# Gated delta rule: the 16 by 16 base solve as two 8 by 8 solves and a corner

### What is the reference?

```python
M = -jnp.tril(jnp.einsum('bhnik,bhnjk->bhnij', k_beta, k) * decay, k=-1)
T = solve_triangular(eye - M, jnp.broadcast_to(eye, M.shape), lower=True)
v_new = jnp.einsum('bhnij,bhnjd->bhnid', T, v_beta)
...
return x + attn(layernorm(x)) + ffn(layernorm(x))
```

### Which lines change?

The solved matrix of a 16 by 16 block has two 8 by 8 blocks on its diagonal. These are now solved together, seven rows with both blocks in one operation (`g=2`). The corner block is then made by two products of 8 by 8 matrices, each one multiplication over 8 x 8 x 8 elements and one sum over the last axis. The intermediate matrix `corner` and the products `corner_prod` lie in free parts of `front`.

```diff
-        Tprod = piece(9, 1)
+        row_prod = piece(9, 1)[:, 64:256]
+        corner = piece(9, 1)[:, 0:64].rearrange("p (c x) -> p c x", x=8)
+        corner_prod = piece(10, 2).rearrange("p (c x j) -> p c x j", x=8, j=8)
...
+        def two_of_8(at):
+            return front[:, at * 256:at * 256 + 272].rearrange("p (g x) -> p g x", g=2)[:, :, 0:128]\
+                .rearrange("p g (c j) -> p g c j", j=SB)[:, :, :, 0:8]
+
+        P8, M8 = two_of_8(8), two_of_8(7)
...
             def solve_rows(a, z):
 
                 for i in range(a, z):
-                    prod = Tprod[:, 0:i * i].rearrange("p (c j) -> p c j", j=i)
-                    after_own(tt(prod, Pb[:, 0:i, 0:i], blkT[:, i, 0:i].unsqueeze(1).broadcast_to([P, i, i]), ALU.mult))
-                    after_own(dve.tensor_reduce(Pb[:, 0:i, i], prod, AX.X, ALU.add))
+                    prod = row_prod[:, 0:2 * i * i].rearrange("p (g c j) -> p g c j", g=2, j=i)
+                    after_own(tt(prod, P8[:, :, 0:i, 0:i], M8[:, :, i, 0:i].unsqueeze(2).broadcast_to([P, 2, i, i]), ALU.mult))
+                    after_own(dve.tensor_reduce(P8[:, :, 0:i, i], prod, AX.X, ALU.add))
+
+            def solve_corner(part):
+
+                if part == 0:
+                    after_own(tt(corner_prod, Pb[:, 0:8, 0:8].unsqueeze(2).broadcast_to([P, 8, 8, 8]),
+                                 blkT[:, 8:16, 0:8].unsqueeze(1).broadcast_to([P, 8, 8, 8]), ALU.mult))
+                    after_own(dve.tensor_reduce(corner, corner_prod, AX.X, ALU.add))
+                else:
+                    after_own(tt(corner_prod, corner.unsqueeze(2).broadcast_to([P, 8, 8, 8]),
+                                 Pb[:, 8:16, 8:16].rearrange("p x y -> p y x").unsqueeze(1).broadcast_to([P, 8, 8, 8]), ALU.mult))
+                    after_own(dve.tensor_reduce(Pb[:, 0:8, 8:16], corner_prod, AX.X, ALU.add))
...
-                if SOLVE <= s < SOLVE + SB - 1:
+                if SOLVE <= s < SOLVE + 7:
                     solve_rows(s - SOLVE + 1, s - SOLVE + 2)
-                if s == SOLVE + SB - 1:
+                if SOLVE + 7 <= s < SOLVE + 9:
+                    solve_corner(s - SOLVE - 7)
+                if s == SOLVE + 9:
                     solve_end()
...
                 if middle:
-                    solve_rows(8, 12 if ahead else 10)
+                    solve_corner(0)
                 if scan:
                     for b in range(B):
                         residuals(h, 3, b)
                 if middle:
-                    solve_rows(12 if ahead else 10, SB)
+                    solve_corner(1)
                     solve_end()
```

### Where does the old version spend its time?

One profiled execution on the slowest core, in us unless ns is written; L12 is line 12 of the kernel. 1 busy time (PEld: TensorE's weight loads), 2 busy tenths in 40 slices (PEclk: granted clock), 3 DMA queues, 4 the chain that ended last, 5 costly groups with the idle time before them and its releaser, 6 DMA issues.

```text
span 1542.9 us, 29091 instructions
## 1 busy us (share of the span) xinstructions
PE 1508.1 (98%) x10826; PEld 1061.0 (69%) x10826; DVE 1089.5 (71%) x2403; ACT 818.1 (53%) x1744; POOL 450.5 (29%) x295
## 2 busy tenths in 40 slices
PE   6999999999998999899999999999999999999988
PEld 4666666767656775667767767767767767667667
DVE  5364545465366435588888888888888888888875
ACT  3444445344423334675675665665665665665652
POOL 1000000006024003343543542542642642641611
PEclk9999999999999999999999999999999999999999
DMA  4343443223144433414424424334424334334311
GB/s 136 99 150 96 157 126 107 64 62 130 51 131 128 121 115 115 105 54 122 108 60 121 106 64 121 99 71 120 103 67 119 92 79 119 92 79 117 85 33 35
DMA packets 235850, 152.60 MB, mean 99 GB/s; under 512 B 162176, under 2 KB 205184, under 8 KB 235712
## 3 DMA queue, kind: packets, MB, share of 16 engines
q1 hardware_dynamic: 232640, 142.35, 33.7%
q0 software_dynamic: 3072, 8.39, 1.7%
HBM read 102.72 MB, written 43.78 MB: 95 GB/s over the span
## 4 chain that ended last, share of the span: by engine, by line
PE 92%; DVE 3%; issue 2%; POOL 1%; DMA 1%; ACT 1%; SPq 0%; POOLq 0%; DVEq 0%; ACTq 0%
PE ps L982 7%; PE ps L844 7%; PE ps L605 7%; PE ps L865 7%; PE ps L700 4%; PE ps L630 4%; PE ps L1118 4%; PE ps L734 4%; PE ps L919 3%; PE ps L886 3%; PE ps L620 3%; PE ps L772 3%; PE ps L782 3%; PE ps L896 3%; PE ps L1141 3%; PE ps L918 3%
## 5 line engine op out<-in xcount | busy, mean ns | idle before, releaser
L2426 POOL TENSOR_TENSOR qg<-qT,Ebc 128x1024 f32<-128x1024 f32 x32 | 74.7, 2356 | 289.2 <-PE ps L919 270.6
L1992 DVE SCALAR_TENSOR_TENSOR cv<-ps,cw,cv 128x1022 f32<-128x1022 f32 (+2 forms) x96 | 122.7, 1279 | 18.9 <-ACT cv L1407 15.0
L1474 ACT ACTIVATE vs<-ps 128x256 f32<-128x256 f32 x128 | 49.0, 383 | 150.2 <-PE ps L886 146.1
L2003 DVE SCALAR_TENSOR_TENSOR cv<-ps,cw,cv 128x1022 f32<-128x1022 f32 (+2 forms) x96 | 122.6, 1277 | 4.6 <-ACT cv L1439 2.2
L865 PE MATMUL ps<-xnT,gz 128*128 128x512 f32 x256 | 121.1, 597 | 2.7 <-DVE MT L2036 2.1
L982 PE MATMUL ps<-wout,xT 128*128 128x256 f32 x480 | 120.7, 394 | 1.3 <-DVE total L2129 1.3
L605 PE MATMUL ps<-xrT,cv 128*128 128x512 f32 x256 | 117.8, 593 | 1.1 <-ACT xrT L1304 0.8
L844 PE MATMUL ps<-xnT,gv 128*128 128x512 f32 x256 | 117.6, 603 | 0.5
L1367 ACT ACTIVATE we<-ps,bias 128x128 f32<-128x128 f32 (+3 forms) x128 | 65.7, 525 | 98.2 <-DVE bias L1812 98.2
L2129 DVE SCALAR_TENSOR_TENSOR total<-ps,rr,total 128x256 f32<-128x256 f32 x240 | 110.3, 480 | 9.2 <-PE ps L982 4.0
L1808 DVE TENSOR_TENSOR ps<-ps,causal_neg 128x128 f32<-128x128 f32 x128 | 37.4, 292 | 105.2 <-PE ps L630 105.2
(11 more groups left out here) (266 smaller groups left out, 3567.8 us busy)
## 6 DMA issues: line engine op xcount, KB each, us to landing
xs_dram<-zeros SPq DMA_DIRECT2D x16, 1024.0 KB, 7.6
dec<-grow_dram SPq DMA_DIRECT2D x32, 512.0 KB, 4.8
Ebc<-erow_dram SPq DMA_DIRECT2D x32, 512.0 KB, 5.1
cv<-in_wqk SPq DMA_DIRECT2D x16, 512.0 KB, 3.6
keys_dram<-T64c SPq DMA_DIRECT2D x15, 512.0 KB, 3.3
sz<-keys_dram SPq DMA_DIRECT2D x60, 128.0 KB, 3.0
xn<-xs_dram SPq DMA_DIRECT2D x47, 128.0 KB, 2.1
ys_dram<-yg SPq DMA_DIRECT2D x47, 128.0 KB, 2.0
```

The source lines that it names most:

```text
L1992: ins = stt(row, pair(bank)[:, :, 0:S - k], cw[:, f, i, TAPS - 1 - k:TAPS - k], row, ALU.mult, ALU.add)
L2003: ins = stt(row, pair(bank)[:, :, 0:S - k], cw[:, n, 2 + r, TAPS - 1 - k:TAPS - k], row, ALU.mult, ALU.add)
```

### What were the times without the change?

| | |
|---|---|
| median of 3 runs | 1544.82 us (1544.05 to 1547.3) |
| span of the profiled execution | 1542.9 us |
| TensorE matmuls busy | 1508.1 us, 98% |
| VectorE busy | 1089.5 us, 71%, 2403 instructions |
| ScalarE busy | 818.1 us, 53% |
| GpSimd busy | 450.5 us, 29% |
| chain that ended last | TensorE 92%, VectorE 3%, issue 2% |

### Faster or slower?

Change in run time: -0.25%.

The kernel with the change takes 1540.13 us (median of 8 runs, 1539.42 to 1540.6); the kernel before, run beside it, 1544.27 us (1542.8 to 1547.3). The ratio is 0.9975, with a 95% interval of 0.9965 to 0.9985: 4.1 us less. The span of the profiled execution fell from 1542.9 to 1538.3 us.

What follows compares the result with a forecast made beforehand. The prediction took TensorE to bound the kernel almost everywhere, except at the last solve. A store 2.5 us earlier there was to take 2.2 us off the end, 1544.8 to 1542.6 us, with a range of 1540.6 to 1545.0 us.

Steps and rivals of the forecast that it cites:

- the first fifteen solves bring nothing: Steady stretch of heads: TensorE busy 699.24 of 700.00 us, so VectorE work removed there only becomes idle time of VectorE.
- VectorE is freed of 1.7 us per solve: Each head's solve on VectorE: old 7.3 us, new 5.6 us, about 1.7 us freed, 27 us over 16.
- the last store comes 2.5 us earlier: Last solve, behind the last residuals: 3.9 us of VectorE work becomes 1.4 us, so the store comes 2.5 us earlier.
- these 2.5 us fit inside VectorE's wait of 2.7 us for the blocks: Between 1470 and 1500 us: VectorE's transposes waited 2.7 us for the solved blocks, enough to take the whole 2.5 us.
- the end moves by what the waits lose, 2.2 us: Kernel end: TensorE takes 1.7 us at once, the rest helps at its next wait for VectorE; 2.2 us off.
- the corner steps, single lumps of 1.4 us, might delay the residuals of each head: Each head: residuals 0.3 us later would add 4.5 us over 15 heads, about 1549 us; chance of over 0.2% slower 0.06.

### Why was the prediction wrong?

The forecast was 2.2 us less, 1542.6 us; measured were 4.1 us less, 1540.1 us, below the range, which began at 1540.6 us. The main cause of the gain is the last of the 16 solves. Its solved blocks are stored to DRAM 2.5 us earlier. VectorE has to transpose them, when they are back, before TensorE can use them, and it starts 1.6 us earlier; TensorE loses these 1.6 us of waits. With the shorter waits its clock no longer falls to 1.2 GHz, which is worth another 2.9 us in the traces. With the new solve in the last place alone the kernel took 1540.0 us; with it in the other fifteen alone 1545.1 us; the kernel before took 1544.3 us and the full change 1540.1 us.

**That the first fifteen solves bring nothing: right.** TensorE was busy 699.3 of 700 us in the steady stretch before and after, while VectorE's busy time there fell by 17 us.

**That VectorE is freed of 1.7 us per solve: the size was off.** It was 1.36 us (21.8 us over 16). All four corner operations were put at 0.70 us. Three were 0.68 to 0.69; the second product took 1.02 us. Its right operand walks down the columns of the solved block, 64 bytes from one element to the next. The Trainium skill, "SBUF — State Buffer", in its note on cachelines, says that accesses which move on to a new 16-byte line each time pay a penalty. This operation agrees (1023 ns against 684 for the same 512 elements), though no run here changed its stride alone. In fifteen solves it is off the path, and in the last one it cost 0.3 us of a store that had more than that to spare (below).

**That the last store comes 2.5 us earlier: right, in part by luck.** The copy in front of it began at 1483.74 us before and at 1481.27 us after. But the work between the last residuals and this copy was put at 3.9 us before and 1.4 us after, and it took 4.27 us (from 1479.47 us) and 1.78 us (from 1479.49 us). Both were too small by the same 0.4 us: the first left out the gaps between 12 operations, the second the slow product.

**That these 2.5 us fit inside VectorE's wait of 2.7 us for the blocks: failed.** That wait hid a second one. Once the blocks came sooner, the transposes waited for ScalarE's copy of the 32 by 32 blocks, which follows a TensorE product of its own (it began at 1492.91 us before and 1492.93 us after, so it had not moved), and they began at 1493.34 instead of 1494.98 us: 1.64 us were gained, not 2.5. A delay of 0.7 us put in front of the store in the new kernel cost nothing (1539.8 us).

**That the end moves by what the waits lose, 2.2 us: failed, and this is the main miss.** It priced the idle time of TensorE, at 2.2 us where 1.64 were measured, and put nothing for what came behind it, which was worth 2.92 us. In the kernel before, two waits of 1.69 and 1.33 us stood within 8 us, and then the granted clock between 1500 and 1510 us averaged 0.66, which is 6.8 us at 1.2 GHz if the rest was at 2.4. In the new kernel the waits there were 1.03 and 0.23 us and the clock stayed at 1.00. The same products, from the output products behind the second wait to the last 64 by 64 ones, took 9.19 us before and 6.27 us after. The prediction had read the window up to 1500 us, where the clock still was 1.00, and not the next.

That the clock is a cost of its own, and not only company of the waits, was shown by leaving the old solve and all its waits in place and giving TensorE products of no use to do in them: the clock stayed at 1.00 and the kernel took 1541.8 us against 1544.5, 2.6 us less (ratio 0.9985, with a 95% interval of 0.9975 to 0.9994, or about 1 to 4 us); the stretch of 9.19 us took 6.10. Holding back the last store in the new kernel by about 2.5 us gave the opposite: waits of 1.9 and 1.3 us, a clock of 0.50 between 1505 and 1510 us, and 1544.9 us.

The Trainium skill, "TensorE: Matmul & The Clock Gate", under Terms, puts the penalty of a slow stretch at its length times one minus the clock's share, so half of the 6.8 us here. An estimate by that rule makes it 3.4 us, and the measured 2.9 us lie somewhat under it.

**That the corner steps, single lumps of 1.4 us, might delay the residuals of each head (the way to a slower kernel): did not happen.** With fifteen solves in the new way the steady stretch of TensorE was as full as before, and the ratio was 1.0005.

The kernel before seems not to lose its clock each time. Of its 49 executions beside the experiments, 35 had a mean granted clock of 0.993 or 0.994 and a median time of 1544.7 us, and 14 had 0.995 to 0.997 and a median of 1541.8 us. The 2.9 us between them are what the traces give for the clock, and the 1.7 us from there to the new kernel (1540.1 us, 0.996 to 0.998) are near the 1.6 us of the waits. No edit set which execution fell into which group, so this agrees with the account and does not prove it.

Not settled: how short the waits must be for the clock to hold, and why it holds in some executions of the same kernel. With fifteen solves in the new way and the last in the old, waits of 1.20 and 1.33 us still left a clock of 0.66 between 1500 and 1510 us.

### What carries over to other kernels?

On a kernel that one engine bounds, look for the place where that engine is not full; here 4 us of 1544 hung on one solve of 16, in the pass with fewer projections for TensorE. Read the granted clock in the stretch behind every wait of TensorE: a wait that leaves the clock low costs its own length and then the slow stretch. And when a wait is to be shortened, ask which other condition of the same instruction is met next, and when.

### What was not expected of the hardware?

Products of no use, put into TensorE's waits, made the kernel faster: 12 products (24 passes, 3.1 us of work) and 2.6 us less in total. Twice as many kept the clock up too but ran over the waits, and the gain was gone (1544.0 us). A product of 512 elements on VectorE took 1023 ns with one operand read down its columns and 684 ns with both read along rows or repeated.
